# An audio tower on eight cores: x and outputs moved as 112 partitions plus a rest, idle-time matmuls, mixing factors on GpSimd, first casts on ScalarE

**Trace summary.** The page is one execution under the profiler, slowest core; times in us unless marked ns, Lnnn a source line. Parts: engine busy times, 40 slices in busy tenths (PEclk is TensorE's granted clock), DMA queues, the critical chain, the costliest instruction groups (busy, mean ns, idle before and its releaser), DMA issues.

```text
span 328.3 us, 6560 instructions; the slowest of 8 cores (326.2 to 328.3 us)
## 1 busy us (share of the span) xinstructions
PE 275.4 (84%) x2388; PEld 252.8 (77%) x2388; DVE 275.8 (84%) x616; ACT 209.2 (64%) x422; POOL 191.5 (58%) x227
## 2 busy tenths in 40 slices
PE   1697524478999799999999999999999999999970
PEld 0687424368998798898788799789999998699970
DVE  2486989799798999998999999899999873578882
ACT  2052610776686788788588888758787768936440
POOL 6076001877646778756566784665654544268892
PEclk9999755559899999999999999999999999999995
DMA  4823000000000000000000000000000000000002
GB/s 137 221 83 65 17 1 0 2 2 0 0 2 0 2 1 2 2 1 2 0 3 2 0 2 0 3 1 3 2 0 2 0 2 2 2 2 0 2 15 46
DMA packets 6075, 5.17 MB, mean 16 GB/s; under 512 B 4404, under 2 KB 5660, under 8 KB 6044
## 3 DMA queue, kind: packets, MB, share of 16 engines
q1 hardware_dynamic: 5501, 4.17, 5.0%
q10 hardware_dynamic: 543, 0.59, 0.7%
HBM read 3.24 MB, written 0.51 MB: 11 GB/s over the span
## 4 chain that ended last, share of the span: by engine, by line
PE 36%; DVE 33%; issue 12%; ACT 8%; DVEq 0%
PE ps L805 17%; DVE fx L1391 8%; PE ps L730 6%; DVE Fh L1400 5%; DVE nmax L1489 4%; PE ps L820 4%; PE ps L835 2%; ACT ps L965 2%; ACT prob L1011 2%; DVE fkh L1417 1%; PE ps L727 1%; PE ps L758 1%; DVE fg L1434 1%; DVE Fl L1407 1%; ACT probT L1020 1%
## 5 line engine op out<-in xcount | busy, mean ns | idle before, releaser
L1180 POOL TENSOR_TENSOR Fl<-fx,Fh 128x496 fp32r<-128x496 f32 x80 | 100.1, 1252 | 64.2 <-DVE Fh L1400 64.0
L805 PE MATMUL ps<-fkh,Fh 128*124 128x248 f32 x384 | 73.0, 300 | 8.1 <-ACT Fh L1097 4.6
L965 ACT ACTIVATE ps<-fq,mix 128x496 f32<-128x496 f32 x96 | 64.3, 681 | 16.4 <-DVE fx L1391 16.2
L1391 DVE SCALAR_TENSOR_TENSOR fx<-fg,mix,ps 128x496 f32<-128x496 f32 x96 | 69.0, 720 | 5.0 <-ACT ps L965 4.8
L805 PE MATMUL ps<-fkh,Fl 128*124 128x248 f32 x384 | 66.6, 283 | 0.5 <-POOL Fl L1180 0.4
L805 PE MATMUL ps<-fkl,Fh 128*124 128x248 f32 x384 | 66.5, 283 | 0.0
L1400 DVE CAST Fh<-fx 128x496 fp32r<-128x496 f32 x93 | 63.6, 684 | 0.0
L805 PEld LDWEIGHTS ps<-fkh,Fh 128*124 128x124 f32 x384 | 55.4, 191 | 10.6 <-issue 4.8
L1011 ACT ACTIVATE prob<-ps,nmax 124x248 f32<-124x248 f32 x128 | 52.4, 462 | 13.6 <-DVE nmax L1489 13.4
L805 PEld LDWEIGHTS ps<-fkh,Fl 128*124 128x124 f32 x384 | 54.4, 189 | 1.1 <-POOL Fl L1180 0.6
L805 PEld LDWEIGHTS ps<-fkl,Fh 128*124 128x124 f32 x384 | 54.8, 191 | 0.0
(11 more groups left out here) (231 smaller groups left out, 479.9 us busy)
## 6 DMA issues: line engine op xcount, KB each, us to landing
halved<-in_halved SPq DMA_DIRECT2D x1, 936.0 KB, 12.6
xt<-in_x SPq DMA_DIRECT2D x3, 250.0 KB
late<-in_late SPq DMA_DIRECT2D x1, 644.0 KB, 13.5
zs<-zh SPq DMA_DIRECT2D x8, 62.0 KB, 2.0
zs<-zl SPq DMA_DIRECT2D x8, 62.0 KB, 2.3
out_dram<-h_all SPq DMA_DIRECT2D x4, 124.0 KB
weights<-in_weights SPq DMA_DIRECT2D x1, 256.0 KB, 13.6
xt<-in_x ACTq DMA_DIRECT2D x1, 250.0 KB
```

The source lines that it names most:

```text
L805: mm = pe.matmul(dst, F_[:, u % 2, o, ft, b * N + t * NT:b * N + (t + 1) * NT], k_[:, par, ft, b * N:(b + 1) * N], start=n == 0, stop=n == ...
L965: nc.scalar.activation(part(n), fq[:, (par + shift) % 2, ft, :], ACT.Copy, scale=mix[:, 0, ft, head:head + 1]).then_inc(part_ready, 1)
L1180: gp.tensor_tensor(Fl[:, u % 2, o, ft, :], fx[:, k % 4], Fh[:, u % 2, o, ft, :].bitcast(F32), ALU.subtract).then_inc(lo_ready[True], 1)
L1391: nv.scalar_tensor_tensor(out=fx[:, k % 4], in0=fg[:, (par + shift) % 2, ft, :], scalar=mix[:, 1, ft, head:head + 1], in1=part(n), op0=ALU ...
```

**Old kernel.**

- time, median of 3 (lowest, highest): 330.47 us (330.42, 330.61)
- the profiled execution: its own time, and the span of its slowest core: 330.05 us, 328.3 us
- busy: TensorE, VectorE, ScalarE, GpSimd: 275.4, 275.8, 209.2, 191.5 us
- chain that ended last: TensorE 36%, VectorE 33%, issue 12%, ScalarE 8%
- largest pieces of the chain: score matmuls 17%, mixing on VectorE 8%, experts' matmuls 6%, casts 5%

**Reference program.**

```python
h = tok(x)        # sign(x) convolved with sign(kernel), 3 taps, + bias, batch norm: 250x128 -> 248x64
h = h + attn(layernorm(h))
h = h + ffn(layernorm(h))

def attn(x):      # 8 heads of 8 channels, 248 tokens
    q, k, v = heads(x @ w_qkv.T + b_qkv)
    dots = einsum('bhnd,bhmd->bhnm', q, k)
    grass = einsum('bhnd,bhmd->bhnm', qr(q).Q, qr(k).Q) ** 2 * grassman_scale
    a = concat([dots * scale, dots ** 2 * riem_scale, grass], axis=1)     # 24 maps
    a = batchnorm(a)                                                      # per map
    a = softmax(einsum('oc,bcnm->bonm', conv_w, a) + conv_b)              # 24 -> 8 heads
    return merge(a @ v) @ w_proj.T + b_proj

def ffn(x):       # 64 -> 256, 8 experts
    H = gelu(x @ W1 + b1)
    p = softmax(H @ Wg + bg)
    return p[argmax] * (H @ Wd[argmax] + bd[argmax])
```

**Modification.** x arrives as partitions 0 to 111 for each pair, and one transfer with partitions 112 to 124 of all pairs; the outputs are stored as rows 0 to 111 and a rest, the last rest from ScalarE's queue. TensorE gets matmuls whose results nobody reads: in the first block from its begin, in the prologue at several places. The factors of the mixing are multiplied on GpSimd in the first block, the mixing itself stands ahead of the elimination, the constant shift behind it. All six first casts are ScalarE's, which had three. GpSimd makes the low parts of weights two steps earlier, between the norms. The masks are asked for ahead of the urgent pack, and a table of exponentials is touched early.

```diff
 XT = TIN // 2
+X_MAIN, OUT_MAIN = 112, 112
 PW = 2 * N
...
         minv = sb("minv", [128, 2 * FT])
+        fac = sb("fac", [128, 1])
         cinv = sb("cinv", [NT, 24])
...
             x_in = [sem(f"x_in_{p}") for p in range(NP)]
+            x_rest = sem("x_rest")
             early_step, tok_std = sem("early_step"), sem("tok_std")
+            busy, busy_ready = sb("busy", [128, 128 + 512], BF16, stack=st), sem("busy_ready")
             eps_ready, ones_ready, pool_step, act_hi = (
...
-                eng.dma_start(xt[:, p].rearrange("p (b t) c -> p b (t c)", b=2),
-                              x[2 * p:2 * p + 2].rearrange("b (p t) c -> p b (t c)", t=2)).then_inc(x_in[p], 16)
+                eng.dma_start(xt[0:X_MAIN, p].rearrange("p (b t) c -> p b (t c)", b=2),
+                              x[2 * p:2 * p + 2].rearrange("b (p t) c -> p b (t c)", t=2)[0:X_MAIN]).then_inc(x_in[p], 16)
+            def load_x_rest(eng):
+                eng.dma_start(xt[X_MAIN:].rearrange("p q (b t) c -> p (q b) (t c)", b=2),
+                              x.rearrange("b (p t) c -> p b (t c)", t=2)[X_MAIN:]).then_inc(x_rest, 16)
...
-                    for p in (0, 1, 3):
+                    load_x(sp, 0)
+                    load_x_rest(sp)
+                    for p in (1, 3):
                         load_x(sp, p)
...
                 def _(pe):
+                    def keep_busy(n, bank):
+                        for _ in range(n):
+                            pe.matmul(ps[:, bank, :], busy[:, 0:128], busy[:, 128:], start=True, stop=True)
+                    pe.wait_ge(busy_ready, 1)
+                    keep_busy(8, Y_BANK + NP - 1)
                     pe.wait_ge(loaded["masks"], 16)
...
                         pe.wait_ge(x_in[p], 16)
+                        if p == 0:
+                            pe.wait_ge(x_rest, 16)
                         for k in range(4):
...
-                    pipeline(((0, turn_x), (1, conv), (3, turn_z), (4, project), (6, grams)))
+                    def early_fill(p):
+                        if p < NP - 1:
+                            keep_busy(4 - p // 2, Y_BANK + NP - 1)
+                        else:
+                            keep_busy(3, X_BANK + NP - 1)
+                    def late_fill(p):
+                        keep_busy(3, Y_BANK if p else X_BANK + NP - 1)
+                    pipeline(((0, turn_x), (1, conv), (1, early_fill), (3, turn_z), (4, project), (6, grams), (5, late_fill)))
...
                 def _(act):
-                    for pack in ("urgent", "masks"):
+                    for pack in ("masks", "urgent"):
                         act.dma_start(packed[pack][:], packs[pack]).then_inc(loaded[pack], 16)
...
                             pool.wait_ge(act_hi, HI_Y)
+                            pool.wait_ge(z_ready, NP)
                             at = slice(Y_LOW, Y_LOW + 1)
                             subtract(y_parts[at], cst["y_bias"][at], y_parts[at].bitcast(F32))
-                    pipeline(((0, norm), (3, low_weights)))
+                            factors()
+                    def factors():
+                        multiply = lambda dst, a, b: link(gp.tensor_tensor(dst, a, b, ALU.mult))
+                        multiply(mbn[:, 0, :], mbn[:, 0, :], mbn[:, 2, :])
+                        multiply(mbn[:, 0, :], mbn[:, 0, :], mbn[:, 3, :])
+                        multiply(cbn_sb[:, 0, :], cbn_sb[:, 0, :], cbn_sb[:, 2, :])
+                        link(gp.tensor_scalar(fac[:], ident[:, TWIN_ROW:TWIN_ROW + 1], 1.0, None, ALU.add))
+                        subtract(fac[:], fac[:], ident[:, UNIT_ROW:UNIT_ROW + 1])
+                        at = slice(1, 2 * FT, FT)
+                        multiply(mbn[:, 0, at], mbn[:, 0, at], fac[:].broadcast_to([128, 2]))
+                    pipeline(((0, norm), (1, low_weights)))
...
+                    nv.memset(busy[:], 1.0).then_inc(busy_ready, 1)
                     link, early = linker(early_step)
...
+            exp_table = sb("exp_table", [128, 1], stack=st)
             gw = sb("gw", [128, D, 2 * D], stack=st)
...
-            MIX_DONE, SHIFT_DONE, UNIT_DONE = 11, 13, 14
+            MIX_DONE, SHIFT_DONE, UNIT_DONE = 6, 8, 9
             PIVOTS_DONE = 2 + 3 * (D - 1)
+            SIGNS_BEGUN = PIVOTS_DONE + 13
...
+            def store(eng, g, rows):
+                eng.dma_start(out[2 * g:2 * g + 2].rearrange("b (t p) c -> p (b t) c", t=2)[rows],
+                              h_all[rows, tiles(g), :]).then_inc(stored, 16)
             with nc.Block() as block:
...
                             sp.wait_ge(res_on_dve, 1)
-                        sp.dma_start(out[2 * g:2 * g + 2].rearrange("b (t p) c -> p (b t) c", t=2),
-                                     h_all[:, tiles(g), :]).then_inc(stored, 16)
-                    sp.wait_ge(stored, 16 * NP)
+                        store(sp, g, slice(0, OUT_MAIN))
+                        if g < NP - 1:
+                            store(sp, g, slice(OUT_MAIN, NT))
+                    sp.wait_ge(stored, 16 * 2 * NP)
...
+                    def keep_busy(n, bank):
+                        for _ in range(n):
+                            pe.matmul(ps[:, bank, 0:PW], whi[:, 0:128], zs[:, 0], start=True, stop=True)
                     def prologue():
...
                                 mm.then_inc(gathered, 1)
+                            if k == T_V:
+                                keep_busy(8, M_BANK)
                             if k == T_G1:
+                                for d in range(4, D):
+                                    pe.wait_ge(b_step, SIGNS_BEGUN + 4 * d)
+                                    keep_busy(3, M_BANK)
+                                keep_busy(4, M_BANK)
                                 pe.wait_ge(filled, 1)
...
                                 mm.then_inc(m_ready, 1)
+                                keep_busy(8, 1)
                             feature(n, k, 0, 0)
+                        keep_busy(8, M_BANK)
...
                                                      ACT.Sqrt).then_inc(b_sqrt, 1)
+                                nc.scalar.activation(exp_table[:], ident[:, 0:1], ACT.Exp)
                             else:
...
-                        act.wait_ge(mixing_step, UNIT_DONE)
                         for n in range(PART_BANKS):
+                            act.wait_ge(mixing_step, UNIT_DONE if n else MIX_DONE)
                             scaled(0, n, 0)
-                        for n in range(FT):
+                        for n in range(TILES):
                             act.wait_ge(mixed_ready, n + 1)
-                            nc.scalar.copy(Fh[:, 0, 0, tile_of(0, n)[-1], :], fx[:, n]).then_inc(hi_ready, 1)
+                            nc.scalar.copy(Fh[:, 0, n // FT, n % FT, :], fx[:, n % 4]).then_inc(hi_ready, 1)
                             scaled(0, n + PART_BANKS, 0)
-                        for n in range(FT + PART_BANKS, 8):
-                            scaled(0, n, 0)
...
                         gate_exps(GATED[1])
+                        act.wait_ge(res_on_dve, 1)
+                        store(act, NP - 1, slice(OUT_MAIN, NT))
...
                         mixing_link(nv.reciprocal(minv[:], minv[:]))
-                        for j in (0, 2, 3):
-                            mixing_link(nv.tensor_tensor(minv[:], minv[:], mbn[:, j, :], ALU.mult))
-                        twin, unit = ident[:, TWIN_ROW:TWIN_ROW + 1], ident[:, UNIT_ROW:UNIT_ROW + 1]
-                        mixing_link(nv.scalar_tensor_tensor(out=inv_pivot[:], in0=twin, scalar=1.0, in1=unit,
-                                                            op0=ALU.add, op1=ALU.subtract))
-                        mixing_link(nv.tensor_scalar(minv[:, 1:2 * FT:FT], minv[:, 1:2 * FT:FT], inv_pivot[:], None, ALU.mult))
+                        mixing_link(nv.tensor_tensor(minv[:], minv[:], mbn[:, 0, :], ALU.mult))
                         mi = minv[:].rearrange("p (a t) -> p a t", a=2).unsqueeze(3).broadcast_to([128, 2, FT, H])
...
                         mixing_link(nv.tensor_tensor(cinv[:], cinv[:], cbn_sb[:, 0, :], ALU.mult))
-                        mixing_link(nv.tensor_tensor(cinv[:], cinv[:], cbn_sb[:, 2, :], ALU.mult))
                         mixing_link(nv.tensor_tensor(cinv[:], cbn_sb[:, 3, :], cinv[:], ALU.subtract))
...
                         shift_factors()
+                        mixing()
                         dve.wait_ge(gathered, 1)
...
                         for d in range(D):
+                            assert steps[0] == SIGNS_BEGUN + 4 * d, steps[0]
                             n = D - 1 - d
...
-                        mixing()
-                        constant_shift()
                         dve.wait_ge(m_ready, 1)
...
                         grassmann()
+                        constant_shift()
                         for n, k in enumerate(PROLOGUE):
...
                             mixed(0, n, 0)
```

(1 more changed line is left out.)

**Forecast.** It saw time to gain outside the matrix-bound middle: waiting for x, VectorE's chain, the half-clock first scores and the end. 3.5 + 2.2 + 2.5 + 1.5 + 1.8 = 11.5 us gave 319.0 us, range 314.5 to 324.

**Effect.** The edit saved 0.9% of the run time.

The changed kernel takes 328.47 us (12 runs, 326.02 to 329.52) against 330.87 us for the kernel before in the same runs: ratio 0.991, 95% interval 0.9886 to 0.9934. It is 2.4 us faster, where 11.5 us were forecast. The profiled execution took 326.37 us; the span of its slowest core went from 328.3 to 324.6 us.

The account below looks back on a forecast made before the run.

Parts of the forecast that it names:

- The start: First block, waiting for x: x about 4 us earlier, of which 3.5 us were kept as gain.
- Its first half: Loads at the beginning: x arrives about 4 us earlier, as DMA engines were only 44% busy in the first 8 us.
- the balance on GpSimd: End of first block: low weights between norms shorten the tail, but delay the last two z about 2 us; factors add 1.5.
- The mixing moved off VectorE's chain: Ahead of the mch copies, mixing and shift stand from 50.89 to 54.23 us; moving them was to save 2.2 us.
- The constant shift: On VectorE, moved from ahead of the mch copies: it was to fit beside the first G products.
- The three casts moved to ScalarE: At the first scores: casts leaving VectorE bring the second head's scores about 1.5 us forward.
- The clock: First scores, TensorE at 0.50 of its clock in 66 to 74 us: idle-time matmuls hold it up, worth about 2.5 us.
- most likely error: At the first scores: VectorE, busy 7.80 of 8 us in 66 to 74, keeps part of the clock's gain.
- The last store: End of the kernel, 6 us after the last vector instruction: spreading the last store is worth about 1.8 us.
- The chances: Whole kernel: faster 0.94, same 0.02, slower 0.04.
- The path to slower: Half-clock fillers stand before M and G products in TensorE's order, GpSimd's reordering eats the early x: about 332 us.

**Why the prediction was wrong.**

The forecast was 319.0 us, a gain of 11.5 us in five terms; the change gave 2.4 us (328.47 against 330.87 us). Stages are compared below by the median of the eight cores, in one execution of each kernel; the gather is the TensorE work that opens the second block. The main cause is GpSimd's order in the first block, worth about 4.2 us (0.0126 of 331). The change puts two subtractions for low weights, 1.95 and 2.41 us, between the layer norms, and the last norm's z, which the projections, Gram matrices and so the whole second block wait for, comes at 23.5 us although x arrives earlier. With the low weights put back behind the norms, and all else of the change kept, the kernel took 324.29 us (ratio 0.9784 to before; the change as it is has 0.991), the gather came 2.03 us earlier, and the end of the median core 2.7 us. The same order, added to a kernel that had only the new transfers, made it 327.34 us instead of 323.98 (ratio 0.9884 instead of 0.9798, 2.8 us). And the new transfers alone, at 6.6 us faster than before, beat the whole change.

Point by point:

- *The start, forecast at 3.5 us earlier: it came 1.3 us later* (the gather at 31.57 instead of 30.24 us, medians of the cores). That step failed, and it is a shortfall of 4.8 us, where 9.1 us of the time are missing. Its first half came out in size, in part by luck: the new transfer of x was to be worth about 4 us, and with the new transfers alone the gather comes 3.74 us earlier. But x itself is turned only 3.0 us earlier. The first block also waited for a load that the prediction did not name: ScalarE's cast of the projection weights, ahead of the first norm in its order, waited for them until 15.57 us, and with the new transfers until 10.26. No run shows the 4 us for x, of which the sum keeps 3.5: what the new transfers alone show is those 3.0 us, and a busy share of the DMA engines in the first 8 us of 0.69, where it was 0.44 (slowest cores). What makes x come earlier with them, no trace shows. Wrong was the balance on GpSimd. The prediction saw that z would be held back by about 2 us (measured with this order added to the new transfers: 2.55 us), and set the shorter tail of low weights against it. But that tail was worth only half a microsecond: from VectorE's last product of the first block to the gather it took 1.11 us before (29.13 to 30.24) and 0.61 us with the change (30.96 to 31.57), where TensorE and VectorE, held back by the last z, end the block themselves. A wait that ends last hides the next one just behind it. It also put the cost of idle-time matmuls in the first block at nothing: without any, the gather comes at 29.81 us, 1.76 us earlier.
- *The mixing moved off VectorE's chain, forecast 2.2 us: 2.5 us from the gather to the copies* (23.86 to 21.40 us; the copies take up the matrices that end the elimination), near the forecast. The constant shift was to fit beside VectorE's first products for the Grassmann features (the G products). It did not, and takes 0.63 us of it back (copies to first G product: 3.84 to 4.46 us).
- *The three casts moved to ScalarE, forecast 1.5 us: 2.5 us* between the two heads' first scores (5.78 to 3.32 us, and 3.29 without the idle-time matmuls). Mis-sized, to the low side; the casts were not tried alone.
- *The clock, forecast 2.5 us: nothing at the first scores, 0.3 us ahead of them, and 2.3 us lost later.* This step failed, first in what the scores wait for. The forecast took TensorE's clock for the limit of the first scores, and it is not: in the kernel before the granted clock in 66 to 72 us was 0.78 on three cores and 0.50 on five, and all eight took 41.7 to 41.8 us from the gather to the first row maximum of the scores. In the changed kernel it was 0.50 in 69 to 72 us on two cores and 0.99 or 1.00 on six, and all took 37.5 to 37.6. More likely VectorE sets the pace: in 66 to 72 us it was busy 6.00 of 6 us on the cores of the kernel before. The forecast had named that as its most likely error, for a part of the gain. Nor did the idle-time matmuls hold the clock up: TensorE stood idle for 4.05 us between the last of them and the first scores, the granted clock was 0.57 in 60 to 67 us on the slowest core, and with all of them left out it was 0.50. Without them the gather to the first row maximum took 37.84 us instead of 37.57, and those 0.3 us lay ahead of the copies. Then TensorE, ahead of VectorE now, waits in slot 3 of the first pair for features of the next pair, 3.03 us on the slowest core and 1.2 to 3.0 us on the others. The clock falls to 0.50 in 78 to 84 us on three cores, to 0.72 on five, and the lead over the kernel before shrinks from 2.86 us at the third row maximum to 0.52 at the sixth. With 24 idle-time matmuls in that wait the clock stayed at 1.00 there on all cores, the lead stayed at 2.0 us up to the sixth row maximum, and the kernel took 326.18 us (ratio 0.9863, where the change has 0.991). The length of the wait did not decide it alone: in the changed kernel the clock also fell, to 0.72, behind a wait of 1.19 us on one core, and without idle-time matmuls one core kept 1.00 behind 3.04 us.
- *The last store, forecast 1.8 us: 2.56 us* (5.90 to 3.34 us from the last VectorE instruction to the end, and 3.34 with the new transfers alone). Right in direction, mis-sized: in that stretch the DMA engines' busy share is 0.37 with the change and was 0.23 before (slowest cores).
- *The chances.* Faster was right; the range, 314.5 to 324, was not: its upper end lets 5 of the 11.5 us go, and the start and the clock together fell short by more than that. Nor had the forecast a term for the spread of the cores, which takes some 2 us of the slowest core's gain. The path to slower that was named, fillers in front of products and GpSimd's order eating the early x, is what happened in part.

A last 0.4 us goes between the sixth row maximum and the end of the epilogue; what takes it was not tried. Nor was the order of the first two packs, or the factors on GpSimd, tried by itself: transfers (+3.74), GpSimd's order (-2.91) and the idle-time matmuls (-1.76) leave 0.4 us of the gather's delay for them, or 1.3 us if the order is taken at the 2.03 us that undoing it gave.

**What to carry to other kernels.**

When a load comes earlier, look at what then stands on the path in order: work moved into a gap that exists only because of the late load will be in the way. Idle-time matmuls earned something here where they filled the last wait before a dense stretch (24 of them in slot 3 gave about 1.6 us), and cost time where real products queued behind them (all those of the change together cost about 1.9 us). The forecast went by the wait that the trace showed first, the one for x; the load that came last, the weights, was on the path too. A bundle is best split at once: one part of this one was worth 6.6 us, and the whole 2.4.

**What the runs showed of the hardware.**

A record of the clock is not enough at the start. In the kernel without idle-time matmuls the windows of two cores (core 2, then core 3) both show 1.00 in 24 to 26 us:

```profile
24.00:26.00 2.00, 2.00 (x40) 1.79 (x42) 1.40 (x4) 0.69 (x2) 1.46 (x7) 1.00 0.48 95
```

```profile
24.00:26.00 2.00, 2.00 (x16) 1.77 (x16) 0.76 (x2) 0.97 (x3) 1.68 (x5) 1.00 0.47 97
```

But the first does 40 matmuls in the time in which the second does 16, and products of 256 columns follow each other every 0.115 us on the first and 0.21 us on the second, where the kernel before (core 4) has score products of 248 columns every 0.11 us at a recorded clock of 1.00 (76 to 79 us) and every 0.21 us at 0.50 (71 to 73 us). The gather starts at 27.7 us on the first and 31.3 us on the second. So the level early in the execution is to be read from the spacing, and it differs from core to core.

Later differences of the same kind spread the cores. In the changed kernel's profiled execution the clock fell on every core after the wait in slot 3, for longer on some: from the third to the sixth row maximum five cores take 9.8 us and three 11.35, where the kernel before takes 8.34 us at a clock of 1.00. From there to VectorE's last instruction all eight take 232.2 to 232.3 us, so nearly all of the spread of 2.0 us at the end is there by the sixth row maximum. The gather has a part in it, as it is late on two cores (32.6 and 32.8 us, against 31.0 to 32.0 on the others). That this also makes the changed kernel's runs spread over 3.5 us is likely but not shown: the slowest core has the mean clock of 0.936 in the eight runs where it takes 326.3 us or more, and none of these was profiled.

The copy of the constant shift, 8 elements, took 0.16 us on every core in the kernel before and 0.71 us in the changed one, where it stands beside a GpSimd subtraction of 128x496 elements; the cause was not tried. It is most of the 0.63 us that the moved shift takes back.
